# Attention steps reordered: transposes behind the value products, query and key projections in two slots

### Which function is being tuned?

```python
q = (xg @ wq[e] + bq[e]).reshape(b, s, h, hd)
k = (xg @ wk[e] + bk[e]).reshape(b, s, h, hd)
v = (xg @ wv[e] + bv[e]).reshape(b, s, h, hd)
att = jnp.einsum('bqhd,bkhd->bhqk', q, k) * sm_scale
att = jnp.where(validg[:, None, None, :], att, -1000000000.0)
att = jax.nn.softmax(att, axis=-1)
y = jnp.einsum('bhqk,bkhd->bqhd', att, v).reshape(b, s, d)
y = y @ wo[e] + bo[e]
out = out.at[bidx, order].add(wg[..., None] * y)
```

### Which lines change?

In TensorE's list the transposes of the value accumulator (slot 2) and of the normalised output (slot 3) come after the slot's value products. The query and key projections, one after the other in slot 6, are split into one in slot 6 and one in slot 7, both after the value products, each with its own semaphores. The transpose of the maxima goes from the end of slot 0's score pairs to the middle of slot 1's, and the output projection from the end of slot 4's pairs to their middle. ScalarE copies the transposed output at the head of slot 3, ahead of that slot's exponential, and the other projections behind exponentials. VectorE splits the maxima at the head of slot 2 and normalises at its end. The part of the diff for GpSimd only replaces its wait on `qk_out` by waits on `q_out` and `k_out`.

```diff
@@ -641,7 +641,7 @@
 
 
     sem = lambda n: t.sem(f"{nm}_{n}")
-    proj_qk, qk_out = sem("proj_qk"), sem("qk_out")
+    proj_q, proj_k, q_out, k_out = sem("proj_q"), sem("proj_k"), sem("q_out"), sem("k_out")
     split_1, split_r, split_2, split_3 = (sem(f"split_{n}") for n in "1r23")
     stacked = [sem(f"stacked{j}") for j in range(NBUF)]
     proj_v, v_out = sem("proj_v"), sem("v_out")
@@ -736,7 +736,7 @@
 
                 def transpose_max():
                     wait_units(pe, max_red, HALVES, u + 2)
-                    wait_units(pe, qk_out, 2, clip(u + 4))
+                    wait_units(pe, k_out, 1, clip(u + 4))
                     if isinstance(u, int):
                         wait_units(pe, v_out, 1, clip(u + 3))
                         wait_units(pe, combined, COMB, clip(u - 1))
@@ -775,20 +776,24 @@
                     wait_units(pe, combined, COMB, clip(u))
                     if isinstance(u, int):
                         wait_units(pe, max_parts, 2, clip(u + 2))
-                        wait_units(pe, qk_out, 2, u + 4)
+                        wait_units(pe, k_out, 1, u + 4)
                     src = cfg.src_kv(u + 3)
                     for k in range(KT):
                         mm = pe.matmul(t.ps_pj[:, k * D:(k + 1) * D], src[:, k * P:(k + 1) * P], t.wv[:, w, :],
                                        start=True, stop=True)
                     mm.then_inc(proj_v, 1)
 
-                def project_qk():
+                def project_q():
                     w = cfg.weight(u + 4, j)
                     wait_units(pe, v_out, 1, u + 4)
                     if not cfg.static_batches and j == 0:
                         wait_group(pe, xb_in, u + 4)
-                    pe.matmul(pj_q, t.wq[:, w, :], cfg.src_q(u + 4), start=True, stop=True)
-                    pe.matmul(pj_k, t.wk[:, w, :], cfg.src_kv(u + 4), start=True, stop=True).then_inc(proj_qk, 1)
+                    pe.matmul(pj_q, t.wq[:, w, :], cfg.src_q(u + 4), start=True, stop=True).then_inc(proj_q, 1)
+
+                def project_k():
+                    w = cfg.weight(u + 4, j)
+                    wait_units(pe, q_out, 1, u + 5)
+                    pe.matmul(pj_k, t.wk[:, w, :], cfg.src_kv(u + 4), start=True, stop=True).then_inc(proj_k, 1)
 
                 def by_key(s, hl):
 
@@ -840,27 +845,29 @@
                         cfg.extra.tensor(pe)
 
                     for n in range(GRP):
+                        if s == 1 and n == GRP // 2 and unit_valid(u + 1):
+                            transpose_max()
+                        if s == 4 and n == GRP // 2 and unit_valid(u - 1):
+                            project_y()
                         if unit_valid(u):
                             by_key(s, n)
                         if unit_valid(u + 2):
                             by_query(2 * s + n // 2, n % 2)
-                    if s == 0 and unit_valid(u + 1):
-                        transpose_max()
-                    if s == 2 and unit_valid(u - 1):
-                        transpose_av()
-                    if s == 3 and unit_valid(u - 1):
-                        transpose_o()
-                    if s == 4 and unit_valid(u - 1):
-                        project_y()
                     if s == 5 and unit_valid(u + 3):
                         project_v()
-                    if s == 6 and unit_valid(u + 4):
-                        project_qk()
                     if s == 0:
                         if unit_valid(u - 1):
                             times_v(SLOTS - 1, u - 1, (j - 1) % NBUF)
                     elif unit_valid(u):
                         times_v(s - 1, u, j)
+                    if s == 2 and unit_valid(u - 1):
+                        transpose_av()
+                    if s == 3 and unit_valid(u - 1):
+                        transpose_o()
+                    if s == 6 and unit_valid(u + 4):
+                        project_q()
+                    if s == 7 and unit_valid(u + 4):
+                        project_k()
 
             steps(pe, step)
 
@@ -894,34 +901,42 @@
                     else:
                         src = t.xnT[:, ds((u + 4).group(0) * S + 0, S)]
                     wait_units(act, proj_v, 1, u + 4)
+                    wait_units(act, proj_k, 1, u + 4)
                     act.activation(t.xb[:, :], src, ACT.Copy).then_inc(xb_in, 1)
 
-                def copy_qk():
+                def copy_q():
                     w = cfg.weight(u + 4, j)
-                    wait_units(act, proj_qk, 1, u + 5)
+                    wait_units(act, proj_q, 1, u + 5)
                     wait_units(act, split_3, 1, clip(u + 3))
                     act.activation(t.qk32[:, j % 2, 0, :], pj_q, ACT.Identity, bias=t.bq[:, w:w + 1],
-                                   scale=cfg.q_scale).then_inc(qk_out, 1)
+                                   scale=cfg.q_scale).then_inc(q_out, 1)
+
+                def copy_k():
+                    w = cfg.weight(u + 4, j)
+                    wait_units(act, proj_k, 1, u + 5)
+                    wait_units(act, split_3, 1, clip(u + 3))
                     act.activation(t.qk32[:, j % 2, 1, :], pj_k, ACT.Identity,
-                                   bias=t.bk[:, w:w + 1]).then_inc(qk_out, 1)
+                                   bias=t.bk[:, w:w + 1]).then_inc(k_out, 1)
 
                 for s in range(SLOTS):
                     if s == SLOTS // 2 and isinstance(u, int) and u == -3:
                         cfg.extra.scalar(act)
                     if s == 1 and unit_valid(u - 1):
                         copy_av(u - 1)
-                    if s == 4 and unit_valid(u - 1):
+                    if s == 3 and unit_valid(u - 1):
                         copy_oT()
-                    if s == 6 and unit_valid(u + 3):
-                        copy_v()
-                    if s == 6 and not cfg.static_batches and j == 0 and unit_valid(u + 4):
-                        copy_batch()
-                    if s == 7 and unit_valid(u + 4):
-                        copy_qk()
                     if unit_valid(u):
                         wait_units(act, score, SLOTS, u, s + 1)
                         wait_units(act, av, SLOTS, u, s - 3)
                         act.activation(t.prob[:, s % 4, :], t.ps_sc[:, s % 2, :], ACT.Exp).then_inc(prob, 1)
+                    if s == 5 and not cfg.static_batches and j == 0 and unit_valid(u + 4):
+                        copy_batch()
+                    if s == 5 and unit_valid(u + 3):
+                        copy_v()
+                    if s == 6 and unit_valid(u + 4):
+                        copy_q()
+                    if s == 7 and unit_valid(u + 4):
+                        copy_k()
 
             steps(act, step)
 
@@ -981,15 +996,15 @@
                 for s in range(SLOTS):
                     if s == SLOTS // 2 and isinstance(u, int) and u == -3:
                         cfg.extra.vector(v)
-                    if s == 1 and unit_valid(u + 1):
+                    if s == 2 and unit_valid(u + 1):
                         split_max()
-                    if s == 3 and unit_valid(u - 1):
-                        normalise()
                     if s == 5 and unit_valid(u - 1):
                         combine()
                     if unit_valid(u + 2):
                         reduce_half(2 * s)
                         reduce_half(2 * s + 1)
+                    if s == 2 and unit_valid(u - 1):
+                        normalise()
 
             steps(v, step)
 
@@ -1001,7 +1016,8 @@
                 src = t.qk32[:, j % 2, :, :]
                 part = lambda n: t.part[:, j % 2, n, :, :]
                 zeros = t.zero[:, :].unsqueeze(2).to_broadcast([P, 2, S])
-                wait_units(pool, qk_out, 2, u + 5)
+                wait_units(pool, q_out, 1, u + 5)
+                wait_units(pool, k_out, 1, u + 5)
                 if unit_valid(u + 2):
                     wait_buf(pool, stacked, DMA_IN, u + 2, (j + 2) % NBUF)
                 wait_units(pool, split_3, 1, u + 4)
```

### Where does the old version spend its time?

How to read it: one execution, slowest core, us unless ns; L and a number is a source line. 1 busy time by engine, 2 the same in 40 slices (tenths; PEclk the granted TensorE clock), 3 DMA queues, 4 the chain that set the end, 5 groups by cost and what they waited for, 6 DMA issues and landing times.

```text
span 937.0 us, 20279 instructions
## 1 busy us (share of the span) xinstructions
PE 732.2 (78%) x7105; PEld 369.4 (39%) x7105; DVE 681.1 (73%) x1414; ACT 513.1 (55%) x646; POOL 229.1 (24%) x218
## 2 busy tenths in 40 slices
PE   3599999675046106883699999999999999999997
PEld 3234444232044004662234444444444444444443
DVE  7678885368977063886578888888888888888861
ACT  3216777426504022443227777777777677777675
POOL 3323310000004000334332232232233233233200
PEclk9559999878568557995559999999999999999998
DMA  6122210000003892000212221211212222222200
GB/s 176 37 67 68 56 54 3 1 0 0 0 1 43 92 116 32 4 2 0 67 52 56 71 60 53 75 53 55 72 53 60 66 55 60 64 61 56 71 3 6
DMA packets 82267, 44.98 MB, mean 48 GB/s; under 512 B 11432, under 2 KB 79592, under 8 KB 82218
## 3 DMA queue, kind: packets, MB, share of 16 engines
q1 hardware_dynamic: 82218, 44.33, 20.6%
HBM read 4.30 MB, written 1.25 MB: 6 GB/s over the span
## 4 chain that ended last, share of the span: by engine, by line
PE 36%; DVE 8%; issue 5%; ACT 2%; SPq 1%; DVEq 0%; DMA 0%; POOL 0%; ACTq 0%
PE ps_av L833 12%; PE ps_sc L802 8%; DVE row_max L936 6%; PE ps_mx L817 3%; PE ps_pj L769 3%; PE ps_pj L790 2%; PE ps_pj L781 2%; ACT attn_av L875 2%; PE ps_pj L791 2%; PE ps_pj L761 1%; DVE attn_o L956 1%; PE ps_pj L770 1%; DVE rden L954 1%; SPq L1027 1%; PE ps_pj L754 1%
## 5 line engine op out<-in xcount | busy, mean ns | idle before, releaser
L936 DVE TENSOR_REDUCE row_max<-ps_mx 128x2 f32<-128x512 f32 x640 | 407.6, 682 | 86.6 <-PE ps_mx L817 82.0
L924 ACT ACTIVATE prob<-ps_sc 128x1024 f32<-128x1024 f32 x320 | 327.8, 1024 | 150.0 <-PE ps_sc L802 148.5
L817 PE MATMUL ps_mx<-region 62*128 62x256 bf16 x1280 | 227.0, 288 | 13.4 <-DVE row_max L936 10.9
L833 PE MATMUL ps_av<-prob,v_aug 128*32 128x256 f32 x2560 | 205.4, 392 | 11.5 <-ACT attn_av L875 10.1
L802 PE MATMUL ps_sc<-region 64*128 64x256 bf16 x1280 | 205.3, 274 | 0.0
L802 PEld LDWEIGHTS ps_sc<-region 64*128 64x128 bf16 x1280 | 96.2, 94 | 137.4 <-issue 100.1
L1008 POOL TENSOR_TENSOR unit_work<-unit_work,zero_col 128x512 bf16<-128x512 f32 x40 | 41.6, 1040 | 371.3 <-ACT unit_work L905 371.3
L817 PEld LDWEIGHTS ps_mx<-region 62*128 62x128 bf16 x1280 | 86.9, 96 | 60.3 <-DVE row_max L936 44.5
L833 PEld LDWEIGHTS ps_av<-prob,v_aug 128*32 128x32 f32 x2560 | 51.4, 108 | 70.9 <-issue 48.6
L1704 DVE TENSOR_TENSOR prob<-ps_mx,region 128x384 f32<-128x384 f32 x64 | 33.8, 551 | 28.3 <-PE ps_mx L1588 20.8
L1010 POOL TENSOR_TENSOR unit_work<-unit_work 128x512 f32<-128x512 f32 x40 | 47.3, 1182 | 3.1
(11 more groups left out here) (254 smaller groups left out, 973.8 us busy)
## 6 DMA issues: line engine op xcount, KB each, us to landing
region<-unit_work SPq DMA_DIRECT2D x480, 64.0 KB
region<-unit_work SPq DMA_DIRECT2D x12, 512.0 KB, 13.8
region<-max_split SPq DMA_DIRECT2D x80, 8.0 KB
out<-x_normed SPq DMA_DIRECT2D x8, 128.0 KB, 1.9
region<-ctx_tok_T SPq DMA_DIRECT2D x24, 8.0 KB
prob<-in_L_ffn_wq SPq DMA_DIRECT2D x1, 256.0 KB, 3.1
prob<-in_L_ffn_wk SPq DMA_DIRECT2D x1, 256.0 KB, 3.8
wv_T<-in_L_ffn_wv SPq DMA_DIRECT2D x1, 256.0 KB, 4.2
```

The lines of the kernel that those rows point to most:

```text
L817: mm = pe.matmul(t.ps_mx[:, half % 2, hl * S:(hl + 1) * S], t.qs[low:low + MAX_ROW, columns(j2, at + qt * P, P)], t.ks[low:low + MAX_ROW, ...
L833: mm = pe.matmul(t.ps_av[hl * QUAD:(hl + 1) * QUAD, g // 2 * S:(g // 2 + 1) * S], v_aug, t.prob[:, s % 4, hl * S:(hl + 1) * S], start=(odd ...
L924: act.activation(t.prob[:, s % 4, :], t.ps_sc[:, s % 2, :], ACT.Exp).then_inc(prob, 1)
L936: v.tensor_reduce(t.mx[:, j % 2, o, 2 * pair:2 * pair + 2, qt], t.ps_mx[:, half % 2, :].rearrange("p (h k) -> p h k", h=2), AX_X, ALU.max) ...
```

### What were the times without the change?

| | |
|---|---|
| Time, median of 3 runs (lowest to highest) | 938.01 us (936.81 to 938.02) |
| The profiled execution: own time, span | 938.78 us, 937.0 us |
| TensorE matmul busy in the span | 732.2 us (78%) |
| VectorE busy | 681.1 us (73%) |
| ScalarE busy | 513.1 us (55%) |
| GpSimd busy | 229.1 us (24%) |
| Maxima reductions (L936) | 640, mean 682 ns, 407.6 us busy, 86.6 us idle ahead of them |
| Score matmuls (L802) | 1280, mean 274 ns |
| Value matmuls (L833) | 2560, mean 392 ns, 11.5 us idle ahead of them |
| Exponentials (L924) | 320, mean 1024 ns |
| Starts of the value accumulator's transposes (L754), two units in a row | 699.76 and 713.75 us |

### Did it help?

Change in run time: +1.2%.

The changed kernel takes 949.02 us, median of four runs (948.14 to 949.98), against 938.01 us before; the ratio is 1.0119, 95% interval 1.0102 to 1.0137. Its profiled span is 946.6 us against 937.0 us.

A forecast was written before the change was run, and what follows sets the result against it. The prediction took TensorE to bound the attention's steps; 0.8 us added less 0.5 to 0.6 removed gave about +0.2 us a step, about +8 us over 40 units: 946 us, range 926 to 957.

The forecast's parts named there:

- The direction: Whole kernel: slower by over 0.2%, given a chance of 0.60; within 0.2% was given 0.09.
- the sum: Each step: 0.8 us added less 0.5 to 0.6 taken off, about +0.2 us; over 40 units about +8 us.
- the 0.8: Time added per step: 0.4 us copy wait, 0.3 us more before the value projection, about 0.1 us for two breaks.
- The wait for the output's copy: Slot 4: projection may start about 1.1 us after the transpose's start, TensorE has about 0.7 us of work, waits some 0.4.
- as forecast (0.3): Value projection waits some 0.3 us more, as the late half's 0.62 us reduction stands ahead of the 0.61 us combination.
- two breaks: Two breaks inside the score pairs, claimed to cost about 0.1 us a step together.
- removed waits: Slots 6 to 1 and the transpose behind the value products: shorter waits, 0.5 to 0.6 us back a step.
- that premise: Attention's steps: TensorE bounds, 38.5 of 40 us busy against VectorE's 33.8; only waits on TensorE's path can change.
- The 0.88 us for which VectorE starved ahead of slot 7: Both projections in slot 6 starve VectorE 0.88 us, then TensorE waits 0.45 in slot 0; splitting was to remove most.
- The wait for the accumulator's copy in slot 1: Slot 1's value products wait 0.27 us for the accumulator's copy; most of this was to go.
- The rival case: Pieces behind value products pack tighter, only removed waits count: 0.4 us a step less, 923 us; faster by over 0.2%: 0.31.
- its clause that the pairs would run while the copy is awaited: Slot 4, in the rival: score pairs run during the output copy's wait, so only removed waits count, 0.4 us a step.

### Why was the prediction right, and where a step was not?

**The direction and the sum held, the sum in part by luck.** Forecast were 946 us and about 0.2 us more a step; measured were 949.02 us and 0.25 us more (14.25 against 14.00 in the second attention). The forecast added 0.8 us and took off 0.5 to 0.6; measured were 0.86 added and 0.61 taken off. But two errors cancel in the 0.8. The wait for the output's copy was put at 0.4 us and is 0.22, and the split of the projections, put at nothing, costs 0.19. Multiplying by 40 was luck too: in the first attention's full steps the change costs 0.07 us, not 0.25, because the combination there takes 0.41 us instead of 0.60, and the unfilled steps at the ends pay unlike the full ones.

**The main cause of the longer time is the output projection's new place, in the middle of slot 4's pairs.** With this move made alone the kernel before took 957.1 us instead of 938.5; with it alone undone the changed kernel took 941.0 us instead of 949.0, so 8.0 of the 11.0 us went. All the rest of the change together costs the other 2.5 to 3 us. In the changed kernel, TensorE reaches the projection while the output's copy is still running (the weight load sat 0.43 us, against 0.21 with the copy done), the late half of the maxima is computed only behind the projection (VectorE idled 1.01 us for it), and the value projection waits for the combination behind that half's reduction. Slot 5 grew from 1.75 to 2.04 us, as forecast (0.3). Slot 4 grew from 2.30 to 2.68: 0.22 us for the copy, 0.09 us for a reduction that had yet to free the maxima's buffer, and 0.07 us for the break inside the pairs (two breaks were forecast at 0.1 together). That the combination is second to the reduction is not the point: with the two exchanged the kernel took 953.0 us, for then the next slot waits for the maxima's buffer.

**The gain was sized right but not kept.** Forecast were 0.5 to 0.6 us back from removed waits; slots 0 to 3 did lose 0.61 us. But the step that gives TensorE back a removed wait treats TensorE as what bounds the loop, and that premise failed in part. VectorE, busy 32.6 of 40 us in the changed kernel, has hardly any idle time (0.07 us) between its first reduction of slot 0 and the middle of slot 4, and TensorE may be only two halves ahead of it. So TensorE comes 0.61 us earlier to slot 4, VectorE only 0.16 us, and TensorE waits. With the projection back at the end of the pairs, where no copy is awaited any more, slot 4 was no shorter (2.76 us), because a reduction had yet to free the buffer, 0.47 us. With each reduction also cut to half the keys (682 to 420 ns), slot 4 took 2.35 us and the whole kernel 916.7 us instead of 941.0. The forecast named only the copy's wait, and beside it lies the one for VectorE: taking the copy's away left the other. With both transposes put back ahead of the value products, slot 4 had no wait (2.37 us), but slots 2 and 3 took 0.29 us more, and the step was 14.23 us. No run halved the reductions in the changed kernel as it stands.

**The split of the projections gave nothing, which was not foreseen.** Made alone in the kernel before, it took 937.2 us against 938.0, no more than the noise. Slot 0 lost 0.30 us; 0.11 us net came back in slots 2 to 4 as waits for VectorE, and 0.19 us in slots 6 and 7. The 0.88 us for which VectorE starved ahead of slot 7, whose end was to bring the gain, was dealt out again: its idle time in slots 6, 7 and 0 was 0.47, 0.88 and 0 before, and 0.51, 0.45 and 0.45 in the changed kernel. The price that the sum left out is in every kernel with the split: slots 6 and 7 together take 3.48 us instead of 3.29. Two projections in a row held the array 1.06 us (from 707.13 to 708.19 in the kernel before); each by itself holds it 0.63 us (712.92 to 713.55 in the changed one), 0.20 us more together. The Trainium skill, TensorEngine Tiling (Array Packing), section Key Properties, says that a change of tiling mode drains the engine; the split makes one more stretch of whole-array work between products that use a part of it, and the 0.20 us is in line with that, but no run here isolated the drain, and the reason for the price stays open.

**The wait for the accumulator's copy in slot 1 was forecast to go for the most part, and did so only in part.** The forecast put the wait at 0.27 us. The copy now starts at 702.60, behind slot 0's exponential, and ends at 703.19, and the value products start at 703.34, with the weight load idle 0.38 us ahead of them against 0.52 us before; where nothing is awaited it is 0.21 us, as in slot 3.

**The rival case failed:** only the removed waits would count, 0.4 us less a step, put at 923 us (40 times 0.4 makes 922). It failed on its clause that the pairs would run while the copy is awaited. The second half of the pairs stands behind the projection in TensorE's list and runs only after it.

On how the bound is named, the Trainium skill, Perfetto Trace Analysis, section Identifying the Most-Contended Engine, takes VectorE's occupancy as a fair measure of how near it is to its limit and warns that matmul busy share is not one for TensorE. The runs bear out the caution: in the changed kernel with the projection behind the pairs, at 98% matmul busy (39.0 of 40 us) and 84% VectorE busy, cutting VectorE's reductions still took off 24.3 us.

### What carries over to other kernels?

Where two engines work through a double buffer, neither one's idle time is slack by its sum: find the stretch of the step in which each runs without a pause, and credit a removed wait only if the other engine has idle time before the next point at which they meet. Before putting a piece of work between two halves that feed another engine, count what that engine has behind the late half; here one reduction and a combination of 0.6 us each behind the late half cost 0.29 us a step, and the early wait and the break 0.21 us more, 18.6 us in all. To test which engine paces a stretch that both seem to fill, shorten one engine's instructions and see which slots move.

### What did the runs show that was not expected?

Two whole-array projections next to each other took 1.06 us, and apart, each between value products and score products, 0.63 us each. Cutting the reductions' input from 512 to 256 elements a partition took them from 682 to 420 ns, so the halved part cost 262 ns, and by a straight line through the two, an estimate, some 158 ns (420 less 262) do not depend on the number of elements. A combination shorter by 0.19 us, in the first attention, made slot 5 shorter by 0.18 us: in the changed kernel almost all of that instruction lies on the path of the step.
